# Graph attention layer: GpSimd issues each step's scatters behind its fetches

### Which function is being tuned?

```python
mask = adj.astype(jnp.float32) + jnp.eye(n, dtype=jnp.float32)
q = (h @ Wq.T + bq).reshape(n, N_HEADS, D_K)
k = (h @ Wk.T + bk).reshape(n, N_HEADS, D_K)
v = (h @ Wv.T + bv).reshape(n, N_HEADS, D_K)
scores = jnp.einsum('nhd,mhd->hnm', q, k) / jnp.sqrt(jnp.float32(D_K))
scores = jnp.where(mask[None, :, :] == 0, jnp.float32(-1000000000.0), scores)
attn = jax.nn.softmax(scores, axis=-1)
ctx = jnp.einsum('hnm,mhd->nhd', attn, v).reshape(n, D_MODEL)
attn_out = ctx @ Wo.T + bo
h1 = _layer_norm(h + attn_out, ln1_g, ln1_b)
ff = jax.nn.relu(h1 @ W1.T + b1) @ W2.T + b2
h2 = _layer_norm(h1 + ff, ln2_g, ln2_b)
```

### What does the change do?

In each step of GpSimd's program the loop over the scatters now stands behind the loop over the fetches. The inverse root stays in front of both. No instruction, wait or buffer is added or taken away. `fetches` covers the steps up to 29; scatters start in step 14.

```diff
             for n in range(STEPS):
                 if (w := half_of(n, 5, NW)) is not None:
                     inverse_root(w)
+                for tile, i in fetches.get(n, ()):
+                    fetch(tile, i)
                 for u, k in outs_at(n - 1):
                     scatter(u, k)
-                for tile, i in fetches.get(n, ()):
-                    fetch(tile, i)
```

### What did one profiled run look like?

How to read it: one execution, slowest core, us unless ns; L and a number is a source line. 1 busy time by engine, 2 the same in 40 slices (tenths; PEclk the granted TensorE clock), 3 DMA queues, 4 the chain that set the end, 5 groups by cost and what they waited for, 6 DMA issues and landing times.

```text
span 667.6 us, 8453 instructions
## 1 busy us (share of the span) xinstructions
PE 513.3 (77%) x2354; PEld 390.6 (59%) x2354; DVE 480.8 (72%) x1150; ACT 319.8 (48%) x673; POOL 362.8 (54%) x389
## 2 busy tenths in 40 slices
PE   2899999806554379885969688999999776899990
PEld 1556655504332267663757567777787565787880
DVE  7565547639798978999849998999765979851112
ACT  1433443415664345764683431565655542646541
POOL 6412212157724558563774188788888888531123
PEclk9999999867856688897997888999999987999995
DMA  7999999999999656876882045445552354300001
GB/s 245 374 402 415 411 411 414 399 402 340 413 410 386 247 169 237 303 279 216 332 238 73 7 129 161 139 132 156 179 163 83 89 157 123 103 17 17 17 18 48
DMA packets 49136, 147.78 MB, mean 221 GB/s; under 512 B 13054, under 2 KB 24076, under 8 KB 40896
## 3 DMA queue, kind: packets, MB, share of 16 engines
q0 software_dynamic: 23792, 71.94, 32.1%
q1 hardware_dynamic: 25296, 75.26, 29.8%
HBM read 141.32 MB, written 20.97 MB: 243 GB/s over the span
## 4 chain that ended last, share of the span: by engine, by line
DVE 46%; PE 23%; DMA 10%; issue 9%; POOL 7%; ACT 3%; SPq 1%; POOLq 1%; DVEq 0%; ACTq 0%
DMA adj_i_sb<-in_adj 7%; DVE score L958 7%; DVE ring L957 7%; DVE ring L977 6%; PE bank L1258 5%; PE bank L1244 5%; DVE ring L981 4%; POOL ring L544 4%; PE bank L1135 3%; PE bank L1153 3%; PE bank L1183 2%; DVE words_left L802 2%; DMA ring<-rec_scratch,rec 1%; DVE words L806 1%; PE bank L1137 1%
## 5 line engine op out<-in xcount | busy, mean ns | idle before, releaser
L544 POOL DMA_INDIRECT ring<-rec_scratch,rec x172 | 207.2, 1205 | 52.2 <-issue 51.9
L604 ACT ACTIVATE adj_b_sb<-adj_i_sb 128x2048 bf16<-128x2048 int32 x64 | 121.9, 1906 | 94.2 <-DMA adj_i_sb<-in_adj 90.3
L1244 PE MATMUL bank<-h1T,w_sb 128*128 128x256 f32 x512 | 126.8, 401 | 13.8 <-ACT uT L678 13.8
L1258 PE MATMUL bank<-w_sb,uT 128*128 128x256 f32 x512 | 120.1, 389 | 3.5 <-ACT uT L678 3.4
L1244 PEld LDWEIGHTS bank<-h1T,w_sb 128*128 128x128 f32 x512 | 101.5, 203 | 32.0 <-issue 17.4
L1258 PEld LDWEIGHTS bank<-w_sb,uT 128*128 128x128 f32 x512 | 97.3, 195 | 18.8 <-ACT uT L678 6.1
L1153 PE MATMUL bank<-adj_b_sb,bit_diag 128*128 128x256 bf16 x512 | 78.7, 317 | 26.9 <-DVE adj_b_sb L793 21.6
L678 ACT ACTIVATE uT<-bank,cols 128x256 f32<-128x256 f32 x128 | 58.3, 474 | 73.4 <-PE bank L1244 73.3
L540 POOL DMA_INDIRECT ring<-rec_scratch,rec x32 | 50.2, 1568 | 66.3 <-issue 50.4
L1153 PEld LDWEIGHTS bank<-adj_b_sb,bit_diag 128*128 128x128 bf16 x512 | 56.9, 113 | 45.1 <-issue 23.9
L1135 PE MATMUL bank<-early,ring 128*128 128x512 f32 x128 | 63.8, 623 | 15.7 <-DMA early<-in_bv 11.7
(11 more groups left out here) (145 smaller groups left out, 706.6 us busy)
## 6 DMA issues: line engine op xcount, KB each, us to landing
adj_i_sb<-in_adj SPq DMA_DIRECT2D x64, 1024.0 KB, 9.4
rec_scratch<-y_sb POOLq DMA_DIRECT2D x12, 384.0 KB, 7.0
ring<-in_xT SPq DMA_DIRECT2D x32, 128.0 KB, 11.7
rec_scratch<-uT POOLq DMA_DIRECT2D x10, 384.0 KB, 8.1
rec_scratch<-ring POOLq DMA_DIRECT2D x10, 384.0 KB, 7.3
ring<-rec_scratch,rec POOLq DMA_INDIRECT x204, 5.0
rec_scratch<-in_x POOLq DMA_DIRECT2D x8, 384.0 KB, 9.3
w_sb<-in_w1T SPq DMA_DIRECT2D x1, 1024.0 KB, 12.1
```

The source lines that it names most:

```text
L544: pool.indirect_dma_start(ring[:, u + 2 + i, :], None, kv_rows, bass.IndirectOffsetOnAxis(rec[:, s, i:i + 1], 0), bounds_check=2 * N - 1, ...
L604: nc.scalar.activation(adj_b_sb[:, i % BB, :], adj_i_sb[:, i % AB, :], ACT.Square, accum_out=row_sum[:, t, half:half + 1]).then_inc(adj_ca ...
L1244: ins = nc.tensor.matmul(ff1_ps_at(u, f), w1_sb[:, k, f * P:(f + 1) * P], h1T[:, k, :], start=k == 0, stop=k == KD - 1)
L1258: nc.tensor.matmul(ff2_bank(u, i)[:, 0:D], uT[:, f, i * P:(i + 1) * P], w2_sb[:, f, :], start=f == 0, stop=False)
```

### What were the times without the change?

| | |
|---|---|
| median of three runs | 667.64 us (665.69 to 668.14) |
| profiled execution | 669.35 us, span 667.6 us |
| GpSimd busy | 362.8 us (54%) |
| VectorE busy | 480.8 us (72%) |
| TensorE busy | 513.3 us (77%) |
| chain that ended last | VectorE 46%, TensorE 23%, DMA 10%, issue 9%, GpSimd 7% |
| fetches of neighbours (L544) | 172 of them, 207.2 us |
| fetches of own records (L540) | 32 of them, 50.2 us |
| scatters (L560) | 32 of them, 45.7 us |

### Faster or slower?

Run time went up by 0.94%.

The changed kernel took 673.0 us (median of six runs, 672.23 to 675.98) beside 667.11 us for the kernel before (six runs, 665.69 to 668.94). The ratio is 1.0094, 95% interval 1.0073 to 1.0115: slower by about 5.9 us. The profiled execution, the slowest of the six, took 675.98 us, span 674.3 us.

The account below looks back on a forecast made before the run. GpSimd was taken to bound the kernel from about 381 to 574 us; one scatter more in its full queue adds 1.5 us, passed to the end: 667.64 + 1.5 = 669.1 us, range 665.3 to 672.0 us.

Parts of the forecast that it names:

- The step that failed: GpSimd's queue: fetches and scatters differ only in which VectorE instruction they meet, so faster would need luckier collisions; no size given.
- What held: GpSimd's full queue: the same fetches and scatters lie between two inverse roots, so the swap itself moves no inverse root.
- Earlier fetches: Fetches start one scatter (1.4 us) earlier, which buys nothing: VectorE waited for a fetched row once, before any scatter.
- The term that was summed: First scatter moves behind the 17.01 us wait into GpSimd's full queue; inverse roots from there come about 1.5 us later.
- The rival that was named: First two moved scatters take 4.86 us each against VectorE: queue loses 5.2 us, kernel 672.8 us; slower by over 0.5%: 0.17.

### Why was the prediction wrong?

It said 669.1 us, 665.3 to 672.0 us, most likely within 0.5%. Measured: 673.0 us, 0.94% slower.

**The main cause.** ScalarE writes a tile's feed-forward result into a `y_sb` buffer only when the scatter that read that buffer four pairs of tiles earlier has landed. For the second tile of a pair that scatter is issued one step ahead of the write, and behind its step's eight fetches it comes too late. ScalarE waited three times, 5.84, 8.86 and 4.93 us (19.6 us), and TensorE behind it up to 7.97 us. With only the odd steps' scatters moved (they hold the second tiles) the kernel took 672.94 us, ratio 1.0092, as the whole change did. With a fifth pair of buffers the three waits vanished, and the change cost 1.0034 against the same kernel without it (670.69 and 668.39 us). With a fifth pair and only the odd steps moved, the stretch from the end of GpSimd's long wait for ring space (381.04 us in the kernel before) to its inverse root of step 31 was 199.54 us, that of the kernel before 199.52 us.

**The step that failed.** The prediction counted who waits for the fetches and who waits for the inverse roots, and ended with: fetches and scatters differ only in which VectorE instruction they meet. Who waits for the scatters' own completion was not asked, and so this term, the main one, was put at nothing. The trace before has no row of such a wait, since the scatters landed in time: that of step 25 was issued at 514.09 us, and ScalarE's write into its buffer began at 520.79 us. Of these 6.7 us the landing took at least 2.4 us, the shortest from issue to landing of any scatter in this trace; the move put the scatter 15.6 us further behind its step's inverse root, far more than what is left. The wait stood in ScalarE's program before and after.

**What held, and where it did not.** Between two inverse roots the work in the queue is the same in either order, and the prediction concluded that the swap by itself moves no inverse root. With the odd steps moved and buffers to spare that is so at the end, 199.54 against 199.52 us, but not throughout: the inverse roots of steps 19 to 23 came 1.2 to 1.3 us later, as a fetch waited 1.88 us (before 0.43 us), as I read it for ring space, and a scatter no longer filled that time. By step 25 this was made good. Earlier fetches bought nothing: after 355 us VectorE shows no wait for a fetched row, before or after.

**The term that was summed.** The scatter of step 14 moved from idle time into the full queue, and the wait ahead of it grew from 17.01 to 27.06 us. The sum put 1.5 us on it; the mean scatter, 1.43 us, and its gap of 0.30 us, which it names, add to 1.7 us. Moved alone, it brought the inverse root of step 31 1.95 us later, and the whole kernel 1.0021 times the time before, with an interval that includes no change (0.9999 to 1.0043); all even steps moved gave 1.0031. With all scatters moved and five pairs of buffers, the inverse root of step 31 stood where it stood with this scatter moved alone (201.48 and 201.47 us behind the fetch), so behind the waits for buffers it is all that the change costs GpSimd's queue. The mechanism and the size were about right. A detail was not: in the changed kernel the scatter itself, begun 0.19 us ahead of the long VectorE multiplication, took 1.05 us, and the inverse root behind it was stretched to 4.71 us. The Trainium skill, "Trainium Architecture — The Big Picture", section "What this means for kernel authors", says that VectorE and GpSimd contend for a shared pair of ports by an exclusive lock. The rows agree: that multiplication ran from 387.32 to 392.01 us, and the inverse root from 388.20 to 392.91 us.

**Why the two costs do not add.** Odd steps alone lost all of it, even steps alone a third, both together no more than the odd ones. While ScalarE and TensorE wait, VectorE is held by them and not by inverse roots: its waits for those fell from 18.6 to 5.8 us, with the odd steps alone moved to 5.3 us, and with a fifth pair of buffers under the odd steps they were 18.6 us again. So inverse roots that come later cost little more where ScalarE waits. On the chain that ended last ScalarE's waits show as 4.04, 0.80 and 7.07 us of "issue", 11.9 us; the stretch from the end of the long wait grew by 5.0 us. I take the difference for waits that stood there before and were covered; it was not followed piece by piece.

**The rival that was named.** The prediction's way to a clearly slower kernel, the first two scatters both stretched to 4.86 us by long VectorE instructions, gave 672.8 us. It came near the measured time by luck: the two took 1.05 and 2.48 us, and the issue time of all scatters fell from 45.7 to 41.7 us.

### What carries over to other kernels?

A store's completion is an input of whoever reuses its buffer: before a store is moved in a queue, look up each wait on its semaphore and count the slack between its landing and the next write into the buffer, as a trace shows no row for a wait that is met in time. In a queue that never runs empty, putting stores behind loads shifts them by the whole batch of loads; either the buffers rotate one round deeper, or the store stays ahead. A moved instruction can also leave idle time for the busy part of its queue, and then it costs time though nothing was added: here 1.95 us for one scatter.

### What did the runs show of the hardware that was not expected?

The row of an indirect DMA on GpSimd says when it was issued, not when its buffer is free. The scatter at 535.29 us ended in the trace at 536.31 us, and ScalarE's write that waits for it began at 538.34 us, 2.0 us later. That is what the Trainium skill says in "Perfetto Trace Analysis", section "DMA Instruction — SWDGE (GPSIMD)": the end that the profiler shows is that of descriptor generation, not of the data's movement.

TensorE's wait cost more than its length. TensorE had run at a granted clock of 1.00 up to 531 us; behind its 7.97 us of idling the stretch 542 to 548 us had 0.50, the 1.2 GHz level. This is the view by stretches of the changed kernel (us, busy us of TensorE, its weight loads, VectorE, ScalarE and GpSimd, granted clock, DMA share, GB/s):

```profile
500.00:531.00 31.00, 28.94 (x142) 23.97 (x141) 23.32 (x45) 16.60 (x47) 25.61 (x20) 1.00 0.35 97
...
542.00:548.00 6.00, 5.97 (x13) 3.98 (x14) 1.86 (x7) 1.09 (x3) 5.15 (x5) 0.50 0.59 178
```

Four matmuls of L1244 took 2.04 us there on the chain and 1.10 us where the clock was full. The kernel before has such drops too, as behind 5.03 us of waiting for VectorE that ended at 536.29 us, and over these two profiled executions the mean clock hardly differs (0.887 before, 0.884 after). How much of the loss the slower clock makes up was not measured.
